# A seventh gathered tile moved off GpSimd in a graph-convolution kernel

### What is the reference?

```python
h = maximum(layernorm(x), 0)                     # x: 6250 x 256, float32
W = einsum('rb,bio->rio', comp, basis)           # 8 relations from 4 bases
msgs = einsum('ni,rio->nro', h, W)[src, edge_type]   # 206250 edges, sorted by dst
agg = segment_sum(msgs, dst)
z = gelu(agg + h @ loop_w + h_bias + h, approximate=False)
out = x + (z - mean(z)) * rsqrt(var(z) + 1e-5) * gamma + beta
```

### Which lines change?

ScalarE keeps three tiles of columns (12 chunks); VectorE gets two whole ones and 96 edges of a third (11 chunks), whose other 32 rows SyncE fetches. POOL gathers 59 tiles instead of 60. The lists for the next superstep are sent as soon as this one's chunks are copied. The flush computes its address ahead of its wait, and the register load of a step's first list comes after the flush instead of before it, except in step 0. ScalarE copies its last two chunks ahead of the second GELU.

```diff
-    COL_TILES = ((7, GT - 2), (7, GT - 1), (9, GT - 1), (10, GT - 2), (10, GT - 1))
+    COL_TILES = ((7, GT - 2), (7, GT - 1), (9, GT - 2), (9, GT - 1), (10, GT - 2), (10, GT - 1))
+    SPLIT, SPLIT_AT = 4, 96
...
-    DVE_TILES, ACT_TILES = (0, 3), (1, 2, 4)
-    DVE_STEPS = tuple((n,) for n in range(8))
+    DVE_TILES, ACT_TILES = (0, 2, 4), (1, 3, 5)
+    DVE_STEPS = ((0, 1), (2, 3), (4, 5), (6,), (7,), (8,), (9,), (10,))
...
-    TURNS = ((6, (0, 1)), (8, (2,)), (10, (3, 4)))
+    TURNS = ((6, (0, 1)), (8, (2, 3)), (10, (4, 5)))
...
+            def fetch_rest(s):
+
+                j, t = COL_TILES[SPLIT]
+                hold(sp, s_agg, s * SG + (j - BACK + 1))
+                to = rows_at(s, j)[:, t, :].bitcast(U8)
+                at = load_rows(P, NROW - P)
+                for i in range(NROW - P):
+                    p = SPLIT_AT + i
+                    sp.dma_start(to[p:p + 1, :], row(at[i])).then_inc(s_rest, 16)
...
-                with nc.Fori(COL0, S_LAST, engines=[mybir.EngineType.SP], hint_back_edge=True) as s:
-                    list_columns(s)
+                def superstep(s, more):
+
                     list_rows(s)
                     hold(sp, s_agg, s * SG - SG + (SP_TILE[0] + 1))
                     fetch_rows(s)
+                    fetch_rest(s)
+                    if more:
+                        hold(sp, s_cold, (s - COL0) * NDC + NDC)
+                        hold(sp, s_cola, (s - COL0) * NAC + NAC)
+                        list_columns(s + 1)
                     store_and_load(s)
...
+                    if with_columns(s) and j == COL_TILES[SPLIT][0]:
+                        hold(pe, s_rest, (s - COL0) * (16 * (P - SPLIT_AT)) + 16 * (P - SPLIT_AT))
...
                 copy_columns(s, 9, 10)
                 act_affine(act, 0, s - 1, P, True)
+                copy_columns(s, 10, NAC)
                 act_gelu(act, 1, s - 1, P)
-                copy_columns(s, 10, 11)
                 act_std(act, 1, s - 1, P)
-                copy_columns(s, 11, NAC)
                 act_affine(act, 1, s - 1, P, True)
...
+                window = acc[:, :, bass.ds(off, WIN)]
+                dve.lower_ap(window)
                 dve.wait_ge(s_agg, g + 1)
-                window = acc[:, :, bass.ds(off, WIN)]
                 nc.vector.tensor_tensor(window, window,
...
-                    listed = load_list(s, chunks[0]) if chunks else None
+                    listed = load_list(s, chunks[0]) if chunks and j == 0 else None
                     if chunks and j == 0:
                         copy_columns(chunks[0], listed)
                     if not first:
                         flush(s, j, off[j])
+                        if chunks and j:
+                            listed = load_list(s, chunks[0])
```

More of the change, by code:

```diff
@@ L69, in build_rgcn, with edges_of @@
     CHUNKS = P // LOADS
-    DVE_TILES, ACT_TILES = (0, 3), (1, 2, 4)
-    DVE_STEPS = tuple((n,) for n in range(8))
-    DVE_CHUNKS = [(i, c) for i in DVE_TILES for c in range(CHUNKS)]
+    DVE_TILES, ACT_TILES = (0, 2, 4), (1, 3, 5)
+    DVE_STEPS = ((0, 1), (2, 3), (4, 5), (6,), (7,), (8,), (9,), (10,))
+    def edges_of(i):
+        return SPLIT_AT if i == SPLIT else P
+    DVE_CHUNKS = [(i, c) for i in DVE_TILES for c in range(edges_of(i) // LOADS)]
     ACT_CHUNKS = [(i, c) for i in ACT_TILES for c in range(CHUNKS)]
-    TURNS = ((6, (0, 1)), (8, (2,)), (10, (3, 4)))
+    TURNS = ((6, (0, 1)), (8, (2, 3)), (10, (4, 5)))
     NEV = len(TURNS)
@@ L106, in build_rgcn @@
     h_table = nc.dram_tensor("h_table", [N, D], F32, kind="Internal").ap()
-    row_table = nc.dram_tensor("row_table", [S_LAST, P], I32, kind="Internal").ap()
+    NROW = P + P - SPLIT_AT
+    row_table = nc.dram_tensor("row_table", [S_LAST, NROW], I32, kind="Internal").ap()
     agg_table = nc.dram_tensor("agg_table", [AGG_ROWS, DB], F32, kind="Internal").ap()
@@ L168, in build_rgcn @@
         assert late + (SG - GS) * GT * D <= HALVES * N
-        gT = [early[:, i * D:(i + 1) * D].rearrange("p (h e) -> p h e", h=HALVES) for i in range(len(COL_TILES))]
+        gT = [(early[:, i * D:(i + 1) * D] if i < 5 else dstT[:, EB * P - D:EB * P]).rearrange("p (h e) -> p h e", h=HALVES)
+              for i in range(len(COL_TILES))]
         stage_h = [early[:, i * D:(i + 1) * D] for i in range(STAGES)]
-        assert max(STAGES, len(COL_TILES)) * D <= 5 * NW
+        assert max(STAGES, len(COL_TILES) - 1) * D <= 5 * NW
         col_act = dstT[0:1, 0:NAC * LOADS].bitcast(I32)
-        assert (NAC + NDC) * LOADS <= EB * P
+        assert (NAC + NDC) * LOADS + D <= EB * P
         xr = sb("xr", [REST_N, D])
@@ L191, in build_rgcn @@
         src_now = sb("src_now", [P, ST], I32)
-        row_at = sb("row_at", [S_LAST, P], I32)
-        row_now = sb("row_now", [1, P], I32)
+        row_at = sb("row_at", [S_LAST, NROW], I32)
+        row_now = sb("row_now", [1, NROW], I32)
         gath = sb("gath", [P, GS, GT, D])
@@ L285, in build_rgcn @@
         s_row = sem("s_row")
+        s_rest = sem("s_rest")
         s_hld = [sem(f"s_hld{i}") for i in range(STAGES)]
@@ L463, in _ @@
                          comp.rearrange("r b -> (r b)").partition_broadcast(P)).then_inc(s_comp, 16)
-            sp.dma_start(row_at[:, :], src[0:S_LAST * ST * P].rearrange("(s t e) -> s t e", t=ST, e=P)[
-                :, SP_TILE[0] * GT + SP_TILE[1], :]).then_inc(s_rsrc, 16)
+            full = src[0:S_LAST * ST * P].rearrange("(s t e) -> s t e", t=ST, e=P)
+            sp.dma_start(row_at[:, 0:P], full[:, SP_TILE[0] * GT + SP_TILE[1], :]).then_inc(s_rsrc, 16)
+            sp.dma_start(row_at[:, P:NROW], full[:, COL_TILES[SPLIT][0] * GT + COL_TILES[SPLIT][1], SPLIT_AT:P]
+                         ).then_inc(s_rsrc, 16)
             for c in range(3, NCHUNK):
@@ L492, in list_columns, with load_rows, row @@
             def list_columns(s):
-                for n, i in enumerate(DVE_TILES):
-                    sp.dma_start(col_dve[0:1, n * P:(n + 1) * P], edges(s, COL_TILES[i], 0, P)).then_inc(s_colsd, 16)
+                at = 0
+                for i in DVE_TILES:
+                    sp.dma_start(col_dve[0:1, at:at + edges_of(i)], edges(s, COL_TILES[i], 0, edges_of(i))
+                                 ).then_inc(s_colsd, 16)
+                    at += edges_of(i)
                 for n, i in enumerate(ACT_TILES):
                     sp.dma_start(col_act[0:1, n * P:(n + 1) * P], edges(s, COL_TILES[i], 0, P)).then_inc(s_colsa, 16)
+            def load_rows(first, n):
+                _, at = nc.values_load_multi_w_load_instructions(
+                    row_now[0:1, first:first + n], engines=[mybir.EngineType.SP], min_val=0,
+                    max_val=(N - 1) * ROW_B,
+                    skip_runtime_bounds_check_because="the copy that uses it checks its own bounds")
+                return at
+            def row(at):
+                return h_bytes[bass.ds(at, ROW_B)].rearrange("(a e) -> a e", a=1)
             def fetch_rows(s):
@@ L503, in fetch_rows @@
                 for p0 in range(0, P, LOADS):
[L504 to L507, removed]
+                    at = load_rows(p0, LOADS)
                     for i in range(LOADS):
[L509 to L512, removed]
+                        sp.dma_start(gath_b[p0 + i:p0 + i + 1, j, t, :], row(at[i])).then_inc(s_row, 16)
+            def fetch_rest(s):
[6 more added lines that the diff above has]
+                    sp.dma_start(to[p:p + 1, :], row(at[i])).then_inc(s_rest, 16)
             def load_block(k):
@@ L542, in _ @@
                     fetch_rows(s)
+                    fetch_rest(s)
[3 more added lines that the diff above has]
+                        list_columns(s + 1)
                     store_and_load(s)
+                list_columns(COL0)
+                with nc.Fori(COL0, S_LAST - 1, engines=[mybir.EngineType.SP], hint_back_edge=True) as s:
+                    superstep(s, True)
+                superstep(S_LAST - 1, False)
                 for q, rows in PAIR:
@@ L731, in turn_columns @@
                     at = place * D + half * P
-                    last = nc.tensor.transpose(p_out[REST][:, at:at + P], gT[i][:, half, :], ident[:, :])
+                    last = nc.tensor.transpose(p_out[REST][0:edges_of(i), at:at + P], gT[i][:, half, 0:edges_of(i)],
+                                               ident[:, :])
                 last.then_inc(s_tp, 1)
@@ L740, in turn_before @@
                             if i in DVE_TILES:
-                                hold(pe, s_cold, (s - COL0) * NDC + CHUNKS * (DVE_TILES.index(i) + 1))
+                                hold(pe, s_cold, (s - COL0) * NDC + len([1 for t, _ in DVE_CHUNKS if DVE_TILES.index(t) <= DVE_TILES.index(i)]))
                             else:
@@ L1204, in scale_rows @@
             def scale_rows():
-                dve.wait_ge(s_rsrc, 16)
+                dve.wait_ge(s_rsrc, 32)
```

(10 more changed lines are left out.)

### Where does the old version spend its time?

One profiled execution on the slowest core, in us unless ns is written; L12 is line 12 of the kernel. 1 busy time (PEld: TensorE's weight loads), 2 busy tenths in 40 slices (PEclk: granted clock), 3 DMA queues, 4 the chain that ended last, 5 costly groups with the idle time before them and its releaser, 6 DMA issues.

```text
span 1892.2 us, 49628 instructions
## 1 busy us (share of the span) xinstructions
PE 1250.1 (66%) x7975; PEld 1148.3 (61%) x7975; DVE 1191.2 (63%) x7020; ACT 1186.7 (63%) x8670; POOL 1408.2 (74%) x1508
## 2 busy tenths in 40 slices
PE   2386686658567676676585676676756756666666
PEld 1375575657556566566575665565755756656656
DVE  6974146676666666666766666666667656666663
ACT  4753227567575676685665766766857657667563
POOL 7777777777777777777777777777777777777772
PEclk9997788789787788797887878877978878888788
DMA  9735743444444444434444444344344444443441
GB/s 333 254 107 143 207 122 109 125 119 115 124 116 116 124 112 121 124 109 124 116 117 125 116 116 124 111 123 124 108 124 115 117 125 117 116 124 108 124 124 50
DMA packets 114705, 242.46 MB, mean 128 GB/s; under 512 B 30295, under 2 KB 64866, under 8 KB 114448
## 3 DMA queue, kind: packets, MB, share of 16 engines
q0 software_dynamic: 71312, 194.78, 36.2%
q1 hardware_dynamic: 41876, 39.06, 6.6%
q10 hardware_dynamic: 1260, 6.40, 0.8%
HBM read 227.31 MB, written 12.81 MB: 127 GB/s over the span
## 4 chain that ended last, share of the span: by engine, by line
ACT 41%; issue 17%; DVE 12%; PE 11%; POOL 7%; ACTq 6%; SPq 2%; DVEq 2%; DMA 2%; POOLq 0%
ACT early L946 32%; PE p_sum L710 9%; POOL gath L591 6%; ACTq L938 5%; DVE early L1275 3%; DVE typ_comp L1135 3%; ACT L831 3%; ACT acc L915 2%; SPq L510 2%; ACT L827 1%; DVEq L1262 1%; DMA early<-h_table 1%; DVE M L1159 1%; PE p_out L660 1%; DVE y_nt L1081 1%
## 5 line engine op out<-in xcount | busy, mean ns | idle before, releaser
L591 POOL DMA_INDIRECT gath<-h_table,src_now x1420 | 1342.5, 945 | 432.8 <-issue 425.2
L710 PE MATMUL p_sum<-M,gath 128*128 128x128 f32 x6400 | 906.5, 310 | 461.8 <-DMA gath<-h_table 132.1
L710 PEld LDWEIGHTS p_sum<-M,gath 128*128 128x128 f32 x6400 | 881.0, 224 | 492.6 <-issue 355.1
L946 ACT COPY early<-hT 128x2 f32 x8064 | 786.7, 190 | 219.9 <-issue 219.5
L1275 DVE TENSOR_TENSOR early<-hT,p_wide 128x2 f32<-128x2 f32 x5376 | 408.2, 152 | 49.0 <-issue 46.3
L1254 DVE TENSOR_TENSOR acc<-acc,p_sum 128x256 f32 x269 | 113.2, 421 | 460.5 <-PE p_sum L710 245.7
L1159 DVE TENSOR_TENSOR M<-here,p_wide 128x768 f32<-128x768 f32 x269 | 256.5, 954 | 9.2
L660 PE MATMUL p_out<-basis_sb,acc 128*128 128x256 f32 (+1 forms) x784 | 193.3, 404 | 19.0 <-DVE acc L1254 18.9
L915 ACT COPY acc<-acc 128x2048 f32<-128x2048 f32 x24 | 45.6, 1901 | 251.7 <-DVE acc L1254 251.7
L660 PEld LDWEIGHTS p_out<-basis_sb,acc 128*128 128x128 f32 (+1 forms) x784 | 158.1, 203 | 49.3 <-issue 24.5
L1149 DVE TENSOR_TENSOR here<-dloc,p_wide 128x192 f32<-128x192 f32 x269 | 94.1, 350 | 32.0 <-issue 30.3
(11 more groups left out here) (111 smaller groups left out, 617.2 us busy)
## 6 DMA issues: line engine op xcount, KB each, us to landing
gath<-h_table SPq DMA_DIRECT2D x2688, 1.0 KB
gath<-h_table,src_now POOLq DMA_INDIRECT x1420
hT<-in_x SPq DMA_DIRECT2D x8, 768.0 KB, 10.2
h_table<-hT ACTq DMA_DIRECT2D x8, 768.0 KB, 7.5
x_nt<-in_x SPq DMA_DIRECT2D x48, 128.0 KB
h_nt<-h_table SPq DMA_DIRECT2D x48, 128.0 KB
early<-h_table SPq DMA_DIRECT2D x48, 128.0 KB, 3.6
out<-y_nt SPq DMA_DIRECT2D x48, 128.0 KB, 2.6
```

The costliest lines, as they stand in the source:

```text
L591: pool.indirect_dma_start(to, None, table, bass.IndirectOffsetOnAxis(ap=index, axis=0)).then_inc(semaphore, 16)
L710: last = nc.tensor.matmul(p_sum[j % MS][:, half * P:(half + 1) * P], rows_at(s, j)[:, t, half * P:(half + 1) * P], M[:, j % MS, t, :, :].r ...
L946: done = nc.scalar.copy(gT[i][:, :, e:e + 1], hT[:, :, bass.ds(at[k], 1)])
```

### How fast was the old version?

| What | Value |
|---|---|
| profiled execution | 1893.97 us, span 1892.2 us, mean granted clock 0.839 |
| POOL busy | 1408.2 us (74%) |
| DVE, ACT, PE busy | 1191.2, 1186.7, 1250.1 us |
| chain that ended last | ACT 41%, issue 17%, DVE 12%, PE 11%, POOL 7% |
| POOL, 1030.67 to 1105.62 us | 60 gathers, 56.7 us busy, 18.3 us idle, all "issue" |
| SyncE, same superstep | 128 rows issued in 48.13 us |

### What did the forecast say?

POOL's gathers and the ScalarE, VectorE and PE chain both bound a superstep at about 75 us. The chain slipping 8 us in each of 21 supersteps adds 168 us while POOL waits: 2055 us, range 1980 to 2095.

### Did it help?

The edit cost 13.8% of the run time.

The changed kernel takes 2151.87 us (median of four, 2150.28 to 2156.05) against 1890.11 us for the kernel before, timed beside it: a ratio of 1.1382, 95% interval 1.1368 to 1.1395. The 262 us more, over the 21 looped supersteps, are 12.5 us for each.

What follows compares the result with a forecast made beforehand.

Steps and rivals of the forecast that it cites:

- SyncE's rows: SyncE's 32 extra rows per superstep: about 12 us, ending before group 10 is due, so counted as nothing.
- the size of the slip: Second statistics, coefficients and group 10 come about 8 us later in every superstep: 21 x 8 = 168 us.
- z's delay: VectorE's first node tile: three extra chunks, 13.5 us, less 0.2 us for each of six steps; z about 12 us later.
- The second term: ScalarE after its first GELU: saves 2.81 us of wait and some 2 us of list load, copies one more chunk, 4.1 us.
- The other side: VectorE's list loads hide behind queued work, the chain keeps up with POOL at 59 gathers: 1863 us; faster had chance 0.08.
- the 26 us of the sum: POOL loses one gather of 1.25 us in each of 21 supersteps: 26 us.

### Why the prediction had the cause right and the size too small

The main cause of the measured 262 us is VectorE's three extra chunks per superstep; a chunk is a load of 32 column numbers into registers and 32 column copies. With them alone taken out, and everything else of the change kept, the kernel took 1887.02 us instead of 2151.87; the kernel before took 1890.11. In what follows, a step is VectorE's work for one of a superstep's eleven groups, z is the sum that VectorE makes for a node tile and ScalarE's GELU takes, the second statistics are ScalarE's square root for the normalization of the second node tile, and the shift is ScalarE's copy of `acc` that ends a superstep.

- **Direction and mechanism held.** The prediction said that VectorE's list loads and copies delay the first node tile's z, that ScalarE's GELU then waits with its remaining chunks behind it, and that POOL waits in turn. In the trace after, z comes 48.2 us after the shift (1018.87 - 970.71) instead of 34.3 us (1061.72 - 1027.38), the GELU waits 9.41 us where it had waited for nothing, and POOL waits for PE for 13.5 us in a superstep where it had waited for nothing.
- **SyncE's rows cost nothing, as said.** With the extra chunks out and the 32 rows kept, the kernel took 1887.02 us.
- **The step that failed is the size of the slip: 8 us per superstep, against 12.5 measured.** Two terms were too small. The first is z's delay: the prediction took 3 x 4.5 us for the extra chunks and gave back 0.2 us for each of six steps, for the flush moved ahead of the load: 12 us in all. z came 13.8 us later. The second chunk of a step takes 2.11 us of idle and 2.54 us of copies, 4.65 us, and almost nothing was given back: a step with one chunk takes as long as before (1005.96 to 1011.38 us from flush to flush, 5.42 us, against 5.43 us), and the load behind the flush only moved the idle, from 1.43 us ahead of the flush to 1.31 us ahead of z. With the extra chunks alone taken out, z came 34.2 us after the shift, so they hold 14.0 us. The GELU came 9.4 us later (48.6 against 39.2 us after the shift) instead of 7.
- **The second term is ScalarE between the first GELU and the second statistics.** The prediction's sum does not come out here: the terms that it named (2.81 us of wait and 2 us of list load saved, 4.1 us for one more chunk) make 0.7 us less, but its total has 1 us more. The stretch took 23.2 us (1019.33 to 1042.54) instead of 19.7 us (1066.60 to 1086.34), 3.5 us more. The named savings and the one more chunk came, and beside them 4.2 us of idle before three chunks (1.69, 1.81 and 0.66 us) that the prediction did not have: list loads of ScalarE that are no longer hidden. The first two come with the late GELU: with VectorE's extra chunks taken out and the same order on ScalarE they were gone, and the stretch took 19.6 us. The order adds to the loss only where that GELU is late: with ScalarE's former order put back alone, the kernel took 2110.92 us, so 1.95 us per superstep come from the two chunks copied ahead of the second GELU.
- **The rest of the sum.** From the second statistics to the next shift the superstep got 1.2 us shorter. Of this, 1.1 us are PE's last 24 matmuls: 4.41 us at a mean granted clock of 0.65, between the levels of 1.2 and 2.4 GHz, after 9.78 us of idle, against 5.50 us at 0.50, the level of 1.2 GHz, after 5.23 us of idle. 9.4 + 3.5 - 1.2 = 11.7 us, the 86.66 us from shift to shift less the 74.95 us of before; the mean over the loop is 12.5 us. TensorE's mean clock fell (0.778 against 0.839 before), but it does not explain the loss: z is late behind list loads and copies, and on the way from the shift to it VectorE waited for PE for 0.26 us only.
- **The late z is not all of it.** With the second chunks moved behind z, the kernel still took 2066.84 us. The prediction's picture, in which only the GELU's date counts, would have given nearly all back; VectorE's stream up to the second statistics had no room for three chunks in either place tried, and the early place adds 4 us per superstep.
- **The other side did not come.** It needed list loads that hide behind queued work. With the three loads left out and the copies kept the kernel took 1988.68 us (one run), so the loads cost 7.8 us per superstep. And even without the extra chunks 59 gathers brought 0.2%, not the 26 us of the sum: POOL was no slower than the chain beside it.

### What carries over to other kernels?

Work that is moved to an engine with a third of its time idle must be laid into that engine's stream step by step: ask whether the idle time is room or only the wait of its own sequencer for the next addresses. Moving a register load from one side of an instruction to the other moves the gap and does not close it: with the loads put back ahead of the flush the kernel took 2162.53 us instead of 2151.87. Where two chains are equally long, as here, taking from one gains next to nothing, and adding to the other costs at once.

### What did the runs show of the hardware?

A load of 32 registers from a list takes 2.10 us on VectorE's sequencer, and the engine stands idle for 2.11 us when 32 copies, one every 0.08 us (2.54 us for all), are what stands directly ahead of it; behind M and a flush the gap is 1.23 us. The Trainium skill, in "Advanced Engine Details and Errata", Sequencer and Instruction Queues, says that the sequencer pushes engine instructions into a queue, where they wait for their semaphores, and carries out control instructions itself, while other engine instructions can be read and queued. If the register load counts as such a control instruction, it can hide behind work that is already in the queue; the trace agrees, as the gap shrinks by 0.9 us where M and a flush stand ahead of the load.

The same extra work on VectorE did not cost the same everywhere: about 14 us of loads and copies per superstep (three chunks of 4.65 us) cost 12.6 us where they stood ahead of the first z, and 8.6 us behind it.
